# Splitting the FFN biases two tiles ahead of the stage boundary, with their scale moved into the reciprocal rows

**Profiler page.** The page is one execution under the profiler, slowest core; times in us unless marked ns, Lnnn a source line. Parts: engine busy times, 40 slices in busy tenths (PEclk is TensorE's granted clock), DMA queues, the critical chain, the costliest instruction groups (busy, mean ns, idle before and its releaser), DMA issues.

```text
span 480.7 us, 7115 instructions
## 1 busy us (share of the span) xinstructions
PE 463.6 (96%) x2344; PEld 229.8 (48%) x2358; DVE 394.8 (82%) x730; ACT 299.4 (62%) x429; POOL 123.4 (26%) x183
## 2 busy tenths in 40 slices
PE   7998999999799999999999998999999999999996
PEld 7776784433344444544554443344444444444442
DVE  2388687656868999999999998999998989888783
ACT  3665997655754888888866766544555544555440
POOL 0000000002222222222333231234544444443510
PEclk9999999999999999999999999999999999999999
DMA  9997000047566999999969854142443344433424
GB/s 264 336 391 301 1 0 1 0 164 278 184 207 174 230 268 226 288 241 240 259 155 210 184 149 76 37 80 57 96 100 79 81 94 91 93 82 80 101 68 109
DMA packets 120381, 73.00 MB, mean 152 GB/s; under 512 B 96160, under 2 KB 102816, under 8 KB 119840
## 3 DMA queue, kind: packets, MB, share of 16 engines
q1 hardware_dynamic: 119520, 72.31, 57.8%
q10 hardware_dynamic: 832, 0.33, 0.3%
HBM read 45.61 MB, written 4.19 MB: 104 GB/s over the span
## 4 chain that ended last, share of the span: by engine, by line
PE 57%; DVE 26%; ACT 10%; issue 4%; DMA 2%; POOL 1%; ACTq 0%; DVEq 0%; POOLq 0%
PE B L986 21%; PE B L1011 10%; DVE RA L1176 7%; PE B L870 5%; PE B L839 4%; ACT RA L603 3%; PE B L897 3%; PE B L925 3%; DVE ssum L1258 3%; DVE RA L1168 3%; PE B L978 2%; ACT RA L610 2%; DVE smax L1230 1%; PE B L781 1%; PE B L762 1%
## 5 line engine op out<-in xcount | busy, mean ns | idle before, releaser
L986 PE MATMUL B<-GA,RA 128*128 128x512 bf16 x512 | 116.2, 380 | 0.0
L925 PE MATMUL B<-VA,RA 128*128 128x512 f16 x384 | 85.5, 379 | 2.4 <-DVE RA L1168 2.4
L897 PE MATMUL B<-GA,RA 128*128 128x512 f16 x384 | 86.2, 379 | 1.1 <-DVE RA L1251 1.1
L986 PEld LDWEIGHTS B<-GA,RA 128*128 128x128 bf16 x512 | 47.5, 98 | 59.9 <-issue 7.3
L711 ACT ACTIVATE GA<-B,unscale 128x512 f32<-128x512 f32 x64 | 43.1, 685 | 34.3 <-PE B L986 30.6
L897 PEld LDWEIGHTS B<-GA,RA 128*128 128x128 f16 x384 | 37.1, 98 | 48.2 <-issue 5.0
L925 PEld LDWEIGHTS B<-VA,RA 128*128 128x128 f16 x384 | 37.4, 98 | 45.9 <-issue 3.4
L1011 PE MATMUL B<-VA 128*128 128x512 bf16 x242 | 56.8, 379 | 1.8 <-DMA VA<-VA 1.0
L1323 DVE SCALAR_TENSOR_TENSOR VA<-B,unscale,GA 128x512 f32<-128x512 f32 x64 | 47.0, 746 | 13.2 <-PE B L986 10.8
L435 POOL TENSOR_TENSOR RA<-RA,rsum 128x1024 f32<-128x1024 f32 x16 | 36.2, 2262 | 82.6 <-DVE rsum L1262 82.6
L1011 PEld LDWEIGHTS B<-VA 128*128 128x128 bf16 x256 | 25.0, 98 | 31.5 <-DVE XA L1371 1.5
(11 more groups left out here) (138 smaller groups left out, 689.1 us busy)
## 6 DMA issues: line engine op xcount, KB each, us to landing
RA<-L_ffn_gate_w SPq DMA_DIRECT2D x16, 512.0 KB, 4.6
RA<-L_ffn_out_w SPq DMA_DIRECT2D x16, 512.0 KB, 4.7
RA<-L_ffn_val_w SPq DMA_DIRECT2D x16, 512.0 KB, 4.8
VA<-L_xattn_Wq SPq DMA_DIRECT2D x4, 1024.0 KB, 12.7
XA<-L_xattn_Wo SPq DMA_DIRECT2D x4, 1024.0 KB, 13.6
XA<-x SPq DMA_DIRECT2D x4, 1024.0 KB, 9.6
out<-XA SPq DMA_DIRECT2D x16, 256.0 KB, 2.2
VA<-L_xattn_w_kc_q SPq DMA_DIRECT2D x4, 384.0 KB, 5.0
```

The lines of the kernel that those rows point to most:

```text
L897: mm = pe.matmul(B01[:, half, :], xnT[:, s, xp, m, :], GA[:, gp, m, b, 512 * half:512 * half + 512], start=(n == 0), stop=(n == 3 * DM - 1))
L925: mm = pe.matmul(B45[s][:, :], probT[:, s, pp, j, :], VA[:, b, vp, j, :], start=(j == 0 and n == 0), stop=(j == NJ - 1 and n == 2))
L986: mm = pe.matmul(bank, xqT[:, s, m, :], w[:, c // 2, 2 * (c % 2):2 * (c % 2) + 2, :, m, :], start=(first and m == 0), stop=(not first and ...
```

**Starting point.**

| | before |
|---|---|
| median of 3 runs | 481.84 us (481.67 to 482.46) |
| the profiled execution: time / span | 482.51 us / 480.7 us |
| TensorE busy | 463.6 us (96%) |
| VectorE busy | 394.8 us (82%) |
| ScalarE busy | 299.4 us (62%) |
| GpSimd busy | 123.4 us (26%) |
| granted TensorE clock | 1.0 throughout |

**Task.**

```python
# x (4, 512, 512), ctx (4, 64, 128); 16 heads; FFN width 2048
def bit_linear(x, w, b):
    gamma_x = clip(max(abs(x), -1), 1e-5); scale_x = 127.0 / gamma_x
    x_dq = clip(round(x * scale_x), -128, 127) / scale_x
    gamma_w = clip(mean(abs(w)), 1e-5)
    w_dq = clip(round(w / gamma_w), -1, 1) * gamma_w        # ternary weights
    return einsum('bsd,hd->bsh', x_dq, w_dq) + b
x = x + tanh(g_xattn[0]) * xattn(layernorm(x), ctx, ...)    # softmax over 64 keys, 16 heads
h = layernorm(x)
gate = silu(bit_linear(h, gate_w, gate_b)); val = bit_linear(h, val_w, val_b)
x = x + tanh(g_ffn[0]) * bit_linear(gate * val, out_w, out_b)
```

**Patch.** The biases are loaded one tile earlier and split at tiles 11 and 12. They are no longer divided by the weight scale; `inverse_rows` multiplies the activation reciprocal by the two weight reciprocals instead, in six GpSimd operations in place of five. At the boundary the statistics of tile 1 move behind the softmax sum of tile 14, clips and roundings of the last units change places with their neighbours, the output bias is loaded ahead of the last units, and each value product waits for its own units alone.

```diff
--- before.py
+++ after.py
@@ -125,7 +125,7 @@
         xqr = raf[:, 4096:4736].bitcast(BF16).rearrange("p (s n) -> p s n", s=2)
         xq = xqr[:, :, 0:D]
         xqT = raf[:, 4736:5376].bitcast(BF16).rearrange("p (s m n) -> p s m n", s=2, m=DM + 1)
-        rcol = xqr[:, :, D:D + P].rearrange("p s (g k) -> p s g k", g=4)
+        rcol = xqr[:, :, D:D + P].rearrange("p s (m g k) -> p s m g k", m=2, g=2)
         xm = xn
         absolute = xn.bitcast(BF16)
 
@@ -159,8 +159,7 @@
         spare_act = sb("spare_act", [P, 1], F32)
         below1 = sb("below1", [P, 1], F32)
         below2 = sb("below2", [P, 1], F32)
-        unit = sb("unit", [P, 1], F32)
-        rest = sb("rest", [P, 2, 2], F32)
+        rest = sb("rest", [P, 3, 2], F32)
         hm = sb("hm", [P, 2, 3], F32)
         ah = sb("ah", [P, 2, 8], F32)
 
@@ -221,7 +220,7 @@
         f_hs, f_hr, f_hq, f_o, f_res, f_x2, f_x3 = (sem(n) for n in ("f_hs", "f_hr", "f_hq", "f_o", "f_res", "f_x2", "f_x3"))
         l_hT = [[sem(f"l_hT{s}{q}") for q in range(2)] for s in range(2)]
         f_hl, f_xb, f_tob, f_r, f_r0 = sem("f_hl"), sem("f_xb"), sem("f_tob"), sem("f_r"), sem("f_r0")
-        s_low, s_unit, s_b0, s_b16, s_brow = sem("s_low"), sem("s_unit"), sem("s_b0"), sem("s_b16"), sem("s_brow")
+        s_low, s_b0, s_b16, s_brow = sem("s_low"), sem("s_b0"), sem("s_b16"), sem("s_brow")
 
         x_t = x.rearrange("b (t p) d -> b p t d", p=P)
         out_t = out.rearrange("b (t p) d -> (b t) p d", p=P)
@@ -334,6 +333,13 @@
                 for k in range(2):
                     sp.dma_start_transpose(out=probT[:, t % 2, k], in_=prob_parts(t)[:, k, :]).then_inc(l_p[t % 2], 16)
 
+            def turn_xq(t, s):
+                sp.wait_ge(f_xq, t + 1)
+                if old(t, 2):
+                    sp.wait_ge(f_v, NC * t - NC)
+                sp.wait_ge(f_r, 6 * t + 6)
+                sp.dma_start_transpose(out=xqT[:, s, :, :], in_=xqr[:, s, :]).then_inc(l_xT[s], 16)
+
             load_sums(0)
             for t in range(NT):
                 if 3 <= t + 1 < NT:
@@ -347,11 +353,13 @@
                         load_unit(unit_p, MATS[t // TB - 1], i, t % 2, t % TB // 2, l_up)
                         if t > TB:
                             turn_terns(t - 1, i)
+                        if t == NT - 1 and i == 0:
+                            turn_xq(0, 0)
                 if t + 1 < NM * TB:
                     load_sums(t + 1)
                 if t - 1 in TURNED:
                     turn_parts(t - 1)
-                if t == NM * TB - 1:
+                if t == NM * TB - 2:
                     sp.wait_ge(a_pv, NT // 2)
                     for g in range(4):
                         half = (gb, vb)[g // 2].rearrange("(a q f n) -> f a q n", a=1, q=2, f=2)[g % 2]
@@ -375,19 +383,11 @@
                     sp.wait_ge(f_x3, t - NT + 4)
                 sp.dma_start(out_t[t], XA[:, t, :]).then_inc(l_out[k], 16)
 
-            def turn_xq(t, s):
-                sp.wait_ge(f_xq, t + 1)
-                if old(t, 2):
-                    sp.wait_ge(f_v, NC * t - NC)
-                sp.wait_ge(f_r, 5 * t + 5)
-                sp.dma_start_transpose(out=xqT[:, s, :, :], in_=xqr[:, s, :]).then_inc(l_xT[s], 16)
-
-            turn_xq(0, 0)
+            sp.wait_ge(a_pT, half_turns(NT - 2))
+            sp.dma_start(ob_sb, ob.rearrange("(a n) -> a n", a=1).to_broadcast((P, D))).then_inc(l_ob, 16)
             for i in range(2):
                 sp.wait_ge(u_tern, 2 * (NT - TB) - 1 + i)
                 turn_terns(NT - 1, i)
-            sp.wait_ge(a_pT, half_turns(NT - 1))
-            sp.dma_start(ob_sb, ob.rearrange("(a n) -> a n", a=1).to_broadcast((P, D))).then_inc(l_ob, 16)
             turn_xq(1, 1)
             for t in range(NT):
                 if t + 2 < NT:
@@ -429,7 +429,6 @@
                 if t == NT - 2:
                     pool.wait_ge(a_xn, NT)
                     rstd2(0, 0)
-                    rstd2(1, 1)
                 pool.wait_ge(a_rec, t + 1)
                 p = prob[:, s, :].rearrange("p (h l) -> p h l", h=H)
                 pool.tensor_tensor(p, p, rsum[:, s, :].unsqueeze(2).to_broadcast((P, H, L)), ALU.mult).then_inc(a_prob, 1)
@@ -444,14 +443,14 @@
                 pool.wait_ge(f_am, 3 * t + 3)
                 if old(t, 2):
                     pool.wait_ge(l_xT[s], 16 * i)
+                pool.tensor_tensor(rest[:, 0, :], gam[:, 2, 0:2], am[:, s, 2:3].to_broadcast((P, 2)), ALU.mult).then_inc(f_r, 1)
                 for k in range(3):
-                    left = am[:, s, 2:3] if k == 0 else rest[:, s, k - 1:k]
-                    pool.tensor_tensor(rcol[:, s, :, k:9:3], left.unsqueeze(2).to_broadcast((P, 4, 3)),
-                                       ones[:, 0:12].rearrange("p (g n) -> p g n", g=4), ALU.mult).then_inc(f_r, 1)
+                    pool.wait_ge(f_r, 6 * t + 2 * k + 1)
+                    pool.tensor_tensor(rcol[:, s, :, :, k:9:3], rest[:, k, :].unsqueeze(2).unsqueeze(3).to_broadcast((P, 2, 2, 3)),
+                                       ones[:, 0:12].rearrange("p (m g n) -> p m g n", m=2, g=2), ALU.mult).then_inc(f_r, 1)
                     if k < 2:
-                        pool.wait_ge(f_r, 5 * t + 2 * k + 1)
-                        pool.tensor_tensor(rest[:, s, k:k + 1], left, rcol[:, s, 0, k:k + 1], ALU.subtract).then_inc(f_r, 1)
-                        pool.wait_ge(f_r, 5 * t + 2 * k + 2)
+                        pool.wait_ge(f_r, 6 * t + 2 * k + 2)
+                        pool.tensor_tensor(rest[:, k + 1, :], rest[:, k, :], rcol[:, s, :, 0, k], ALU.subtract).then_inc(f_r, 1)
 
             rstd(0, 0)
             rstd(1, 1)
@@ -462,6 +461,7 @@
                     pool.wait_ge(f_r0, 1)
                 attend(t, t % 2)
                 if t == NT - 2:
+                    rstd2(1, 1)
                     inverse_rows(0, 0, 0)
 
             def add_outcome(t):
@@ -638,9 +638,8 @@
 
                 if n == 0:
                     act.wait_ge(l_b, 64)
-                    act.wait_ge(s_unit, 3)
-                    act.activation(bias, bias, ACT.Copy, scale=unit[:, :]).then_inc(s_b0, 1)
-                act.wait_ge(s_b0, n + 1)
+                else:
+                    act.wait_ge(s_b0, 1)
                 act.activation(bias16, bias, ACT.Copy).then_inc(s_b16, 1)
 
             def sums(t, s):
@@ -659,9 +658,11 @@
                 if t:
                     prob_high(t - 1, 1 - s)
                 if t == NT - 1:
-                    tern(t - 1, 1)
+                    x_integers(0, 0, 0)
                 act.wait_ge(a_sub, t + 1)
                 act.activation(prob[:, s, :], prob[:, s, :], ACT.Exp, scale=scl[:, 2:3]).then_inc(a_exp, 1)
+                if t == NT - 1:
+                    tern(t - 1, 1)
                 if t == 0:
                     v_high_part(NJ - 1, 0)
                 if t < NT - 2:
@@ -670,24 +671,22 @@
                         x_part(t + 2)
                 if t == 0:
                     sums(0, 0)
-                if t == NT - 2:
-                    bias_part(0)
-                if t >= TB:
+                if t in (NM * TB - 1, NM * TB):
+                    bias_part(t - NM * TB + 1)
+                if TB <= t < NT - 1:
                     tern(t, 0)
                     if t < NT - 2:
                         tern(t, 1)
-                if t == NT - 2:
-                    x_integers(0, 0, 0)
 
             v_high_part(NJ - 2, 0)
             v_high_part(NJ - 2, 1)
             for t in range(NT):
                 attend(t, t % 2)
-            bias_part(1)
             prob_high(NT - 1, 1)
+            act.activation(spare_act[:, :], ones[:, 0:1], ACT.Silu)
+            tern(NT - 1, 0)
+            x_integers(1, 1, 0)
             tern(NT - 1, 1)
-            act.activation(spare_act[:, :], ones[:, 0:1], ACT.Silu)
-            x_integers(1, 1, 0)
 
             def outcome_of(t, s):
 
@@ -990,13 +989,13 @@
             def gate_val(t, s, h, i):
 
                 bias_rows(t, s, h, i)
-                if not old(t, 1) and h == 0:
-                    for k in range(2):
-                        pe.wait_ge(l_t[k], 16 * (NT - TB))
                 if old(t, 1) or h:
                     for c in range(2 * h, 2 * h + 2):
                         product(s, c, B01[:, c % 2, :], wgT).then_inc(f_g, 1)
                 for c in range(2 * h, 2 * h + 2):
+                    if not old(t, 1):
+                        for k in range(2):
+                            pe.wait_ge(l_t[k], 16 * (NT - 2 * TB + c + 1))
                     product(s, c, val_bank(c), wvT).then_inc(f_v, 1)
 
             def project(t, s, i, q):
@@ -1238,9 +1237,8 @@
                             stats(t + 2, s)
                         elif t == NT - 2:
                             dve.wait_ge(a_xn, NT)
-                            for k in range(2):
-                                for part in range(3):
-                                    x_stats(k, k, part)
+                            for part in range(3):
```

(24 more changed lines are left out.)

**Effect.** Run time stayed within half a per cent, down by 0.25%.

The changed kernel takes 480.46 us (median of 11 runs, 480.3 to 481.09) against 481.84 us (median of 11 runs, 481.36 to 482.46): ratio 0.9975, 95% interval 0.9965 to 0.9984, so 1.2 us of 482 (0.8 to 1.7); the medians differ by 1.38 us. The profiled span went from 480.7 to 479.3 us.

A forecast was written before the change was run, and what follows sets the result against it. Where the change acts, the prediction took TensorE as full with VectorE just behind. 481.84 - 2.4 (both waits) + 1.4 (new waits from tile 13 to tile 14's transposes) = 480.8 us, range 479.7 to 482.2.

The forecast's parts named there:

- the last low part of the probabilities is late because it stands behind the two bias passes: Before the mix of tile 15: the low part (L1168) stands behind two L1279 passes, making TensorE wait 1.62 us.
- the passes in the full tiles 11 and 12 push the subtraction of tile 13 to 260.2 us, and TensorE loses 0.8 us: Tiles 11 to 14: moved VectorE passes delay tile 13's subtraction about 2.0 us; tile 14's scores cost TensorE about 0.8 us.
- a clip ahead of the sum of tile 14 costs another 0.8 us at the transposes: Tile 14: the clip delays GpSimd's product by about 1.7 us; the transposes wait for it, another 0.8 us.
- both old waits, 2.43 us, go: From 270 to 300 us: TensorE's waits for VectorE before the mixes of tiles 14 (0.81 us) and 15 (1.62 us) vanish.
- The way to the other side: Full tiles 11 and 12, clip ahead of the sum: TensorE loses about 3 us against 2.4 returned, 482.9 us; slower 0.16.

**Why the time was right and the attribution only in part.**

The forecast was 480.8 us with a range of 479.7 to 482.2; the kernel took 480.46 us. The time fell as forecast, the reason given for it was half wrong.

**The main cause.** The gain comes from the changed order of VectorE's and ScalarE's work around the last two attention tiles, and not from moving the bias split into tiles 11 and 12. The kernel before with the order alone changed, split and scale left as they were, took 479.75 us (ratio 0.9951, 2.4 us faster). With the split alone moved to tiles 11 and 12 it took 482.45 us (1.0012). With everything changed but the split put back at the boundary it took 479.42 us (0.9945), against 480.46 us (0.9975) with it moved: the move takes back some 1.2 us of what the order brings (1.0 by the medians, 1.4 by the ratios).

**Step: "the last low part of the probabilities is late because it stands behind the two bias passes."** This was half of the cause. In the old order the passes did hold it up: with the passes alone moved away, TensorE's last mix no longer waited, and VectorE was free 1.03 us before ScalarE's copy was there. But the passes don't do it alone: with both still ahead of that low part and the order changed, the last mix waited 0.74 us, and 0.35 us with the scale in the reciprocal rows too, instead of 1.62. From there, with the clips put back, it waited 1.47 us, and the kernel took 480.21 us. The rows of the kernel before show what the forecast left out:

```profile
283.82 3.11 DVE L1176 TENSOR_SCALAR RA<-RA,gam 128x1024 f32<-128x1024 f32 x2
283.99 2.40 POOL L435 TENSOR_TENSOR RA<-RA,rsum 128x1024 f32<-128x1024 f32 x1 [5.48 <-DVE rsum L1262]
...
286.86 1.27 DVE L1279 SCALAR_TENSOR_TENSOR VA<-VA,below 128x1024 f32<-128x1024 bf16 x1
```

Two clips followed the reciprocal sums of tile 15 at once and ran beside GpSimd's product; they took 3.11 us for what takes 0.8 us apiece elsewhere, and the first bias pass began only behind them. In the new order one clip runs ahead of the sum and the other behind the second pass. With the split at the boundary, a bias pass took the place of the clips and 1.28 us, unslowed, and most of the second fits where VectorE would only wait for ScalarE's copy, 1.85 us in the changed kernel. In the new order the passes were nearly free at the boundary: 479.42 us there, and 479.61 us in tiles 10 and 11.

The Trainium skill, "SBUF — State Buffer", section "Who interferes with whom", says that VectorE in a 2-port mode, or with two SBUF inputs against a GpSimd instruction that reads SBUF, contends with GpSimd, and that the one issued first holds the pair for its whole instruction. The traces agree: the bias pass, which has two SBUF inputs, started 0.17 us ahead of the product and kept its 1.28 us, while the product took 2.87 us instead of 1.90; the tiny scale operation on 128x2 elements issued behind it took 1.87 us, up to the product's end.

**Step: "the passes in the full tiles 11 and 12 push the subtraction of tile 13 to 260.2 us, and TensorE loses 0.8 us."** This held: the subtraction came 1.95 us later (measured from the mix of tile 10, the reference mix, which the change leaves where it was), the scores of tile 14 waited 0.77 us and started at 260.25. The same passes one tile earlier cost far less (479.61 us, one wait of 0.30 us): up to tile 11 VectorE waits 0.80 us a tile for ScalarE's copy, and the subtraction came only 1.08 us later.

**Step: "a clip ahead of the sum of tile 14 costs another 0.8 us at the transposes."** The size was near and the place wrong. The transposes of tile 14 did not wait: GpSimd's product took 1.90 us instead of 2.40 with the statistics beside it, and ended at 276.07, 0.8 us before the forecast's time for it, and TensorE, held up before, came to them only at 276.49. What the forecast had not seen was the mix of tile 12, whose probabilities are turned by DMA and whose low part was late with VectorE: 0.55 us. New waits were 1.32 us where the forecast had about 1.4, so that the sum came out right is in part luck: one of its terms was another one.

**Step: "both old waits, 2.43 us, go."** They did; the trace shows none from 270 to 300 us. 2.43 - 1.32 = 1.11 us against the 1.29 us by which the last mix starts earlier and the 1.2 us measured. The first of them, 0.81 us ahead of the mix of tile 14, was put down to the moved statistics. In the changed kernel it went because TensorE itself came later: the low part that it needs started at 281.04 us, in the kernel before at 280.90. With the split at the boundary that low part came 2.1 us earlier by the reference mix, and the wait was gone for good. There it stayed away with the statistics put back and with the clips put back, so either move is enough. The late value weights and the additional GpSimd operation per tile cost nothing to speak of: from the start of the last mix to the end of the span it is 188.8 us in both kernels.

**The way to the other side** priced the move at 3 us against 2.4 returned and gave 482.9 us; by its own terms it is 481.84 + 0.6 = 482.4 us. That is near what the move alone takes (482.45 us), but not for its reason: there the new waits were 1.65 us, and only the last old one, 1.62 us, was returned. It left out that the order brings more than it costs.

**What stays open.** The order has several parts. Putting the statistics of tile 1 back cost nothing (479.17 us), and putting the clips back cost 0.8 us. Clips back and statistics moved still gained 1.8 us against the kernel before, so the parts overlap. How much of the rest falls to the scale, the earlier load of the output bias and the value waits was not separated. No run has the old order with the split in tiles 10 and 11. There the last wait should go as it did with the split in 11 and 12, at a smaller price in new waits, so a better-placed move may well bring part of the gain without the new order; that is not shown.

**What to carry to other kernels.**

A wait that ends with a certain instruction can have more than one cause among those that stand in front of it: look for the stretched ones too (here two clips at 3.11 us beside GpSimd), and for idle time further on in which the suspect would be free. Here the move removed the last wait at the price of new ones, and the reordering cut it from 1.62 to 0.74 us, or to 0.35 with the scale moved, without new ones. Work moved out of a crowded spot must be followed to where it lands, tile by tile, including the transfers that hang on it; a tile with a slack of 0.8 us took it, the next one did not. When a change bundles a move and a reordering, measure each alone: here one brings 2.4 us, and the other takes some 1.2 of it back.

**What the runs showed that I had not expected.**

- The same VectorE normalisation (128x512 f32) took 0.54 us when it started 0.16 us ahead of GpSimd's product and 2.12 us when it started 0.55 us behind it; the order of issue decided over 1.5 us.
- An operation on 128x2 elements took 1.87 us beside GpSimd's product, against 0.22 us elsewhere in the same kernel.
- GpSimd's product itself took 1.90, 2.40 or 2.87 us, by what VectorE had issued just ahead of it: statistics, a clip, or a pass with two SBUF inputs; with the normalisation ahead it took 2.13 us.
